# Adding x to the back transposes of y on TensorE, and copying the sum out with ScalarE

### What does this kernel compute?

```python
x = x + wkv(time_decay, time_first, layernorm(x), ctx)   # token mixing
x = x + ffn(layernorm(x), Wg, bg, W1, W2)                # experts, on rows gathered by routing

# wkv, per batch and channel, over the tokens t:
y_t = (e1 * aa + e2 * v_t) / (e1 * bb + e2)              # aa, bb: decaying sums of e^k v and e^k
```

### What was edited?

VectorE no longer adds x. TensorE first multiplies the identity with the 128 by 512 tile of x into `ps_y`, and the four pieces of y are then accumulated onto it, by plain fp32 matmuls against the identity instead of transposes. ScalarE copies the finished tile to `x1_sb`, at set places in its own order. Semaphores and buffers are as before.

```diff
@@ scalar @@
+            def residual(b, h, t):
+                i = TT * h + t
+                if i == 0:
+                    at_least(act, x1_out, 16 * b)
+                if h == 0:
+                    at_least(act, z_ready, TT * (b - 1) + t + 1)
+                act.wait_ge(yt_ready, 2 * TT * b + i + 1)
+                nc.scalar.copy(x1_sb[:, t, h * HALF:(h + 1) * HALF], ps_y[:, i % 2]).then_inc(x1_ready, 1)
...
+                    if b and c in (0, 2, 3):
+                        half, t = {0: (0, 2), 2: (1, 0), 3: (1, 2)}[c]
+                        residual(b - 1, half, t)
+                        residual(b - 1, half, t + 1)
+                    if c == 7:
+                        residual(b, 0, 0)
+                        residual(b, 0, 1)
...
             copy_z_t(B - 2, 0)
+            residual(B - 1, 0, 2)
             copy_z_t(B - 2, 1)
+            residual(B - 1, 0, 3)
             factor(B - 1, CC - 1)
-            for i in range(2, CC):
+            copy_z_t(B - 2, 2)
+            for t in range(TT):
+                residual(B - 1, 1, t)
+            for i in range(3, CC):
                 copy_z_t(B - 2, i)
@@ vector @@
-                nc.vector.tensor_tensor(x1_sb[:, t, cols], x_sb[:, b % XB, t, cols], ps_y[:, i % 2],
-                                        ALU.add).then_inc(x1_ready, 1)
...
@@ tensor @@
                 at_least(pe, x1_ready, 2 * TT * b + i - 1)
+                pe.wait_ge(x_in[b % XB][t], 16 * (b // XB + 1))
+                nc.tensor.matmul(ps_y[:, i % 2], ident[:], x_sb[:, b % XB, t, h * HALF:(h + 1) * HALF],
+                                 start=True, stop=False, skip_group_check=True)
                 for c in range(4):
-                    last = nc.tensor.transpose(ps_y[:, i % 2, c * P:(c + 1) * P],
-                                               y_sb[:, 4 * h + c, t * P:(t + 1) * P], ident[:])
+                    last = nc.tensor.matmul(ps_y[:, i % 2, c * P:(c + 1) * P],
+                                            y_sb[:, 4 * h + c, t * P:(t + 1) * P], ident[:],
+                                            start=False, stop=(c == 3), skip_group_check=True)
```

More of the change, by code:

```diff
@@ L461, in batch @@
                 chunk(b, 0)
[L462 to L465, removed]
+                if not b:
                     input_stats(1, 0)
@@ L473, in batch @@
                 chunk(b, 2)
-                if b:
-                    residual(b - 1, 1, 0)
-                    residual(b - 1, 1, 1)
                 chunk(b, 3)
-                if b:
-                    residual(b - 1, 1, 2)
-                    residual(b - 1, 1, 3)
                 chunk(b, 4)
@@ L492, in batch @@
                 chunk(b, 7)
-                residual(b, 0, 0)
-                residual(b, 0, 1)
             input_stats(0, 0)
@@ L505, in _ @@
                 batch(b)
-            residual(B - 1, 0, 2)
-            residual(B - 1, 0, 3)
             output_stats(B - 1, 0)
-            for t in range(TT):
-                residual(B - 1, 1, t)
             output_stats(B - 1, 1)
```

### What does the profiler show before the change?

How to read it: one execution, slowest core, us unless ns; L and a number is a source line. 1 busy time by engine, 2 the same in 40 slices (tenths; PEclk the granted TensorE clock), 3 DMA queues, 4 the chain that set the end, 5 groups by cost and what they waited for, 6 DMA issues and landing times.

```text
span 3072.6 us, 35691 instructions
## 1 busy us (share of the span) xinstructions
PE 2807.4 (91%) x12876; PEld 2348.9 (76%) x12876; DVE 2228.7 (73%) x2549; ACT 1358.4 (44%) x1939; POOL 1380.2 (45%) x952
## 2 busy tenths in 40 slices
PE   3677754999999999999899999999999999999998
PEld 2576753788878888888788888887888888877886
DVE  7999847877667776676577766775777666657775
ACT  5787722444444434444444344444443344434332
POOL 5988812335452253355433433456333333345333
PEclk9666656999999999999999999999999999999999
DMA  4454231456655546466645474566454644454445
GB/s 165 164 180 174 113 117 55 137 171 230 238 186 173 171 132 170 152 221 215 223 160 183 127 189 151 202 226 226 164 185 137 168 153 154 154 182 160 153 153 112
DMA packets 251324, 516.68 MB, mean 168 GB/s; under 512 B 16528, under 2 KB 82064, under 8 KB 251152
## 3 DMA queue, kind: packets, MB, share of 16 engines
q1 hardware_dynamic: 237184, 480.32, 45.3%
q0 software_dynamic: 13968, 34.08, 5.1%
HBM read 324.56 MB, written 189.79 MB: 167 GB/s over the span
## 4 chain that ended last, share of the span: by engine, by line
PE 76%; DMA 3%; DVE 3%; POOL 2%; issue 1%; ACT 0%; SPq 0%; DVEq 0%; POOLq 0%; ACTq 0%
PE bank L1822 25%; PE bank L1823 25%; PE bank L1824 25%; PE bank L1815 1%; DMA x_ring<-x_rows 1%; DMA raw<-in_L_ffn_W_dram 1%; DMA h_lo<-h_rows 1%; POOL ta L1193 1%; DMA b<-in_L_ffn_W_dram 1%; DVE over L1429 0%; DVE counts L1480 0%; DVE x_lo L1429 0%; POOL hs L1167 0%; POOL hs L1169 0%; DMA x_rows<-z_rows,index 0%
## 5 line engine op out<-in xcount | busy, mean ns | idle before, releaser
L1822 PE MATMUL bank<-v_hi,h_hi 128*128 128x512 f32 x1792 | 705.9, 394 | 28.2 <-DVE v_lo L1429 10.4
L1822 PE MATMUL bank<-x_hi,w_hi 128*128 128x512 f32 x1792 | 700.8, 391 | 5.0 <-DVE x_lo L1429 3.3
L1824 PE MATMUL bank<-v_hi,h_lo 128*128 128x512 f32 x1792 | 701.5, 391 | 0.0
L1823 PE MATMUL bank<-v_lo,h_hi 128*128 128x512 f32 x1792 | 701.4, 391 | 0.0
L1823 PE MATMUL bank<-x_lo,w_hi 128*128 128x512 f32 x1792 | 698.4, 390 | 0.0
L1824 PE MATMUL bank<-x_hi,w_lo 128*128 128x512 f32 x1792 | 698.3, 390 | 0.0
L1429 DVE TENSOR_TENSOR h_lo<-h_lo,h_hi 128x1024 fp32r<-128x1024 f32 x224 | 318.7, 1423 | 255.9 <-ACT h_hi L1256 255.9
L1256 ACT CAST h_hi<-h_lo 128x1024 fp32r<-128x1024 f32 x224 | 235.4, 1051 | 514.8 <-DMA h_lo<-h_rows 509.0
L1822 PEld LDWEIGHTS bank<-v_hi,h_hi 128*128 128x128 f32 x1792 | 339.1, 189 | 101.2 <-issue 31.4
L1822 PEld LDWEIGHTS bank<-x_hi,w_hi 128*128 128x128 f32 x1792 | 337.2, 188 | 76.3 <-ACT w_hi L1244 5.4
L1824 PEld LDWEIGHTS bank<-v_hi,h_lo 128*128 128x128 f32 x1792 | 338.9, 189 | 71.3
(11 more groups left out here) (195 smaller groups left out, 4064.2 us busy)
## 6 DMA issues: line engine op xcount, KB each, us to landing
h_lo<-h_rows SPq DMA_DIRECT2D x224, 512.0 KB, 4.1
raw<-in_L_ffn_W_dram SPq DMA_DIRECT2D x64, 1024.0 KB, 5.5
h_rows<-hs SPq DMA_DIRECT2D x64, 1024.0 KB, 4.4
b<-in_L_ffn_W_dram SPq DMA_DIRECT2D x128, 512.0 KB, 6.0
h_rows<-hp SPq DMA_DIRECT2D x64, 768.0 KB, 3.4
x_ring<-x_rows SPq DMA_DIRECT2D x84, 256.0 KB, 5.9
x_sb<-in_x_dram SPq DMA_DIRECT2D x32, 512.0 KB, 5.4
v_sb<-in_ctx_dram SPq DMA_DIRECT2D x32, 512.0 KB, 9.7
```

Of the source, the lines that this page charges most:

```text
L1822: nc.tensor.matmul(out, lh, rh, start=first, stop=False, skip_group_check=True)
L1823: nc.tensor.matmul(out, lh, rl, start=False, stop=False, skip_group_check=True)
L1824: return nc.tensor.matmul(out, ll, rh, start=False, stop=stop, skip_group_check=True)
```

### How fast was the old version?

| | |
|---|---|
| median time | 3075.72 us |
| time of the profiled execution | 3074.36 us |
| its span | 3072.6 us |
| TensorE, VectorE, ScalarE, GpSimd busy in the span | 91%, 73%, 44%, 45% |
| token mixing | from 0 to about 436 us |
| TensorE busy, and granted clock, 154 to 199 us | 34.32 us, 0.69 |
| TensorE busy, and granted clock, 379 to 424 us (the end of token mixing) | 36.09 us, 0.56 |
| VectorE idle in the first 560 us before its scans, waiting for `now` of ScalarE | 20.3 us |

### Faster or slower?

Slower: a run takes 2.7% more time than it did.

The kernel became slower: 3159.85 us (median of 4 runs, 3154.86 to 3162.90) against 3076.80 us of the kernel before in the same comparison, a ratio of 1.027 (95% interval 1.0249 to 1.0291). The profiled execution took 3162.90 us, its span is 3161.2 us.

A forecast was written before the change was run, and what follows sets the result against it. The prediction took VectorE to bound token mixing, with GpSimd and ScalarE close behind. Its terms, 0 for the batches and +6 us for the end of token mixing, gave 3082 us, range 3056 to 3120.

The forecast's parts named there:

- the 6 us that the forecast added: End of token mixing: six y tiles lie bare on the chain and add 6 to 8 us, entered in the sum as +6.
- the batches: Batches of token mixing: VectorE's saving and its new waits were taken to cancel, entered in the sum as 0.
- VectorE bounds token mixing: Token mixing: VectorE, busy 42.71 of 45 us a batch, is relieved of 5.4 us, saving 20 to 25 us in all.
- A plain fp32 product repeats its pass: TensorE's y tiles: two to four passes, 0.8 to 1.6 us a tile at full clock, twice that at half.
- The upper end of the price: TensorE's y tiles: four passes for true FP32, 1.6 us a tile at the full clock and twice that at half.
- The reason taken from the trace of the kernel before: TensorE: sixteen plain fp32 products of 4 columns took 3.41 us, sixteen transposes of 128 columns 3.91, so plain products repeat work.
- The third tile waits for ScalarE's late copy: Twice a batch in token mixing: next chunk's transposes stand behind two such tiles, giving VectorE 4 to 6 us new waits a batch.
- Six bare tiles at the end: End of token mixing: six tiles lie bare on the chain and add 6 to 8 us.
- the sum: The forecast's total over the kernel: 0 for the batches, +6 for the end of token mixing.
- On the other side: Token mixing: dense products hold the clock up, tiles stay short, VectorE's relief counts, time 3060 us; faster had chance 0.32.

### Why was the prediction right in its direction and wrong in its size?

The kernel took 3159.85 us, 83 more than before, where 3082 and at most 3120 were forecast. The main cause of the 83 us: twice a batch ScalarE copies a pair of finished tiles at the end of a long step, so TensorE gets the two halves of `ps_y` back late, and then runs two long tiles before the transposes that the next chunk needs. With those two pairs of copies moved forward in ScalarE's order, and nothing else changed, the kernel took 3101.91 us against 3073.01 before, and so gave back some 54 of the 83 us of loss. With only TensorE's order changed, so that the waiting tiles stood behind the next chunk's transposes, it took 3102.68 us against 3077.62.

That the kernel became slower, as was held the likeliest, was in part luck: the chance given was 0.48, and the 6 us that the forecast added stood at the end of token mixing, which cost 4.9 us; the batches, which cost 80.7, stood at nothing.

- *VectorE bounds token mixing, and relieving it of 5.4 us a batch could save 20 to 25 us in all.* The work did go, 41.3 us of it, but none of it became time. With y transposed as before, x left out and the two pairs of copies moved forward the kernel still took 3085.60 us against 3073.01, and VectorE's waits for ScalarE's scaled copy rose from 20.3 to 58.7 us. VectorE had been busy nearly always, but its relief only laid bare the steps of other engines: at one batch's start in that run it waited 3.50 us for the scaled copy while ScalarE worked 6.6 us without a pause, the two moved copies among it, and then waited only 0.60 us for TensorE. So at that place ScalarE's own work set the pace. How the last 12.6 us divide between ScalarE's 35 us of added work and the pairs of copies that stayed late was not separated.
- *A plain fp32 product repeats its pass, two to four times, and a tile costs 0.8 to 1.6 us at the full clock and twice that at half, with the clock between 1 to 1.5 us more than before.* The upper end of the price was right and slightly passed: 1.75 and 3.5 us. The product of x took 0.86 us at the full clock (237.41 to 238.27), against 0.20 us for one pass of the same width. The Trainium skill, FP8 and Floating Point Precision, section TensorE Precision Notes, states four passes for true FP32; the trace agrees, four times 0.20 is 0.80. The reason taken from the trace of the kernel before did not carry, though: sixteen products of 4 columns took 3.41 us, but their sixteen weight loads took 3.54 us over the same stretch, so they show no repeated pass. And 1 to 1.5 us more was too little: the 64 tiles kept TensorE busy for 175.28 us instead of 57.55, 1.84 us more each. Length alone did not make the loss: with the long tiles and a copy by VectorE at its old places the kernel took only 3086.16 us against 3077.62.
- *The third tile waits for ScalarE's late copy, with the next chunk behind it, and VectorE gets 4 to 6 us of new waits a batch, about what it saved.* The mechanism is the one found; the size of this term is the step that failed. The new waits in front of the scans were 113.8 us, 14.2 a batch. The term held the growth of four tiles, 1 to 1.5 us each, and nothing for the later release of `ps_y`. At the two places of one batch, its start and its middle, the two tiles held back the next chunk's transposes for 5.54 and 6.45 us where they had held them back for 1.71 and 1.65, together 8.6 us more; and TensorE waited 3.71 and 4.19 us ahead of them where it had waited not at all and 2.64 us, together 5.3 us more. The sum is 13.9 us, close to the 14.2. VectorE's two waits behind them were 7.94 and 8.40 us, where it had waited 1.74 us and not at all. Neither part does it alone: the late copy with short tiles (y transposed, x left out) cost 37.5 us, the long tiles with VectorE's prompt copy 8.5, both 83.
- *Six bare tiles at the end add 6 to 8 us.* Nearly right. From VectorE's last combine, which starts at 385.02 us before and at 465.75 after, to the end of token mixing it took 51.7 us before and 56.6 after, 4.9 us more. The other 80.7 us are the batches, for which the sum had said 0: the new waits there were to be no more than what VectorE saved.
- *On the other side, dense products hold the clock up, and the kernel ends at 3060 us.* The clock did rise, from a mean of 0.71 to 0.76 in token mixing, and to 0.84 with the two pairs of copies moved forward. Tiles stayed long all the same, 2.74 us on average, and VectorE's relief did not count: even with short tiles and the moved copies the kernel lost 12.6 us.

### What carries over to other kernels?

When work is moved from a busy engine to one with idle time, look at where in the second engine's order the moved instruction stands, and at who waits for the buffer that it frees. Add up the whole chain behind that wait, from the late release through the tiles to the next chunk's first instruction, rather than the growth of each piece; a late release and a longer tile together cost more than both alone (83 against 46 us here). A busy share of 95% does not say that relief becomes time: the next engine's step may be nearly as long.

### What did the runs show of the hardware?

The long tiles of plain products came with a higher granted clock than the short ones of transposes. With two pairs of ScalarE's copies moved forward in both, token mixing had a mean clock of 0.73 with transposes and of 0.84 with the long plain products (which hold x as well); whether the length or the kind of the work did it was not separated. These are windows over token mixing, first of the run with transposes:

```profile
0.00:445.00 445.00, 283.48 (x1536) 264.23 (x1536) 324.42 (x459) 327.00 (x481) 323.51 (x276) 0.73 0.41 152
```

and of the run with long tiles:

```profile
0.00:461.00 461.00, 335.94 (x1920) 276.35 (x1920) 324.37 (x459) 326.34 (x481) 323.81 (x276) 0.84 0.40 146
```

The instructions on `ps_y` alone, in the same two runs:

```profile
0.00:530.00 530.00, 55.19 (x256) 47.28 (x256) 34.47 (x64) 0.70 0.39 140
...
0.00:530.00 530.00, 150.54 (x640) 104.61 (x640) 34.50 (x64) 0.79 0.38 139
```

TensorE's busy time grew by 52 us, but that of its y tiles by 95 us (150.54 against 55.19). The other 43 us came back in its other work, which was the same in number and shorter at the higher clock: the products for the gate, for one, took 62.8 us instead of 76.2. In the kernel after, all sixteen tiles that stood behind a wait of 3.4 to 5.3 us started at the lower level and took 3.4 to 3.8 us from the first start to the last end, at a mean clock of 0.50 to 0.58. Behind waits of 1.29 us, in the run with the moved copies, four tiles ran at the upper level throughout, in 2.0 us. So a long wait ahead of TensorE went with longer work behind it, though tiles without a wait met the lower level as well (from 234.27 us in the kernel after, 3.3 us).

A wide plain fp32 product is two matmul records of 128x512 in the trace, and the four narrow ones of a tile are eight.

A copy of 128x512 fp32 out of PSUM took 590 ns on ScalarE and 681 ns on VectorE, and VectorE's copy cost the same as its sum with x (680 ns).
